# First attention of a ViT tower: features cut into 128 and 64 instead of 96 and 96

### What does this kernel compute?

```python
def ff(y):
    return jax.nn.gelu(y @ ff1_w + ff1_b) @ ff2_w + ff2_b      # 192 -> 768 -> 192

def sparse_attn(y):
    qkv = (y @ qkv_w + qkv_b).reshape(B, nW, WIN, 3, NH, dh)   # 192 -> 576
    q, k, v = (qkv[:, :, :, 0], qkv[:, :, :, 1], qkv[:, :, :, 2])
    scores = jnp.einsum('bwqhd,bwkhd->bwhqk', q, k) * dh ** (-0.5)
    a = jax.nn.softmax(scores, axis=-1)
    o = jnp.einsum('bwhqk,bwkhd->bwqhd', a, v).reshape(B, N, D)
    return o @ proj_w + proj_b

identity = x
x = ff(x)
x = sparse_attn(x) + identity
```

### What was edited?

The 192 features of `yt` are now a chunk of 128 partitions and one of 64. The chunk of 64 is kept for two token groups at once: partitions 0 to 63 hold it for the even tiles of 128 tokens, partitions 64 to 127 for the odd ones. In the feed-forward's second product the chunk of 128 takes the whole array; the chunk of 64 is computed with two products of 64 output columns by 256 tokens in the two column halves of TensorE. In the query, key and value products the chunk of 64 is contracted by products of 64 rows in the two row halves of TensorE, paired so that two neighbours write different banks; a semaphore of TensorE itself keeps the next pair behind the first. Output chunks of queries and keys remain 96 and 96. `qkv_sb` is loaded by four transfers in place of one, six small ScalarE copies near the start lay out the bias, and the second key chunk of half 0 moves ahead of the tasks `mixB` and `mixC`.

```diff
-    t += qkv(0)[2:3] + [("mixB", i) for i in range(3)] + [("mixC",)] + qkv(0)[3:]
+    t += qkv(0)[2:4] + [("mixB", i) for i in range(3)] + [("mixC",)] + qkv(0)[4:]
...
-        yt = sb("yt", [CH, CHUNKS, T])
+        yt_all = sb("yt", [128, CHUNKS, T])
+        yt = yt_all[0:CH]
...
+        def rest(h):
+            return yt_all[:, 1, h * HALF // 2:(h + 1) * HALF // 2]
+        def every_other(ap, r):
+            return ap.rearrange("p (i r t) -> p i r t", r=2, t=128)[:, :, r, :]
+        def group(r):
+            return slice(LOW * r, LOW * r + LOW)
...
-            sp.dma_start(qkv_sb[:], qkv_w).then_inc(s["dma_qkv"], 16)
+            def split_rows(dst, w, name):
+                n = 128 - CH
+                sp.dma_start(dst[0:CH, 0], w[:, 0]).then_inc(s[name], 16)
+                sp.dma_start(dst[CH:128, 0], w[0:n, 1]).then_inc(s[name], 16)
+                for r in range(2):
+                    sp.dma_start(dst[group(r), 1], w[n:CH, 1]).then_inc(s[name], 16)
+            split_rows(qkv_sb, qkv_w, "dma_qkv")
...
-                act.activation(yt[:, 1, half(h)], bank[0:CH, :], ACT.Identity, bias=cols_sb[0:CH, 13:14],
-                               scale=pw[0:CH, 13:14]).then_inc(s["yt1_ready"], 1)
+                act.activation(rest(h), bank[:, 0:HALF // 2], ACT.Identity, bias=ff2_bias[:, 1:2],
+                               scale=pw[:, 13:14]).then_inc(s["yt1_ready"], 1)
...
-                dve.tensor_scalar(yt[:, 0, half(h)], bank[0:CH, :], pw[0:CH, 13:14], cols_sb[0:CH, 12:13],
+                dve.tensor_scalar(yt_all[:, 0, half(h)], bank[:, :], pw[:, 13:14], ff2_bias[:, 0:1],
                                   ALU.mult, ALU.add).then_inc(s["yt0_ready"], 1)
...
-                        ins = pe.matmul(bank[0:CH, :], ff2_hl[:, b, m, CH * c:CH * c + CH], hh[:, a, m, half(h)],
-                                        start=n == 0, stop=n == len(by_weight) - 1)
+                        if c == 0:
+                            ins = pe.matmul(bank[:, :], ff2_hl[:, b, m, 0:128], hh[:, a, m, half(h)], **limits)
+                        else:
+                            for r in range(2):
+                                ins = pe.matmul(bank[group(r), 0:HALF // 2].rearrange("p (i t) -> p i t", t=128),
+                                                ff2_hl[:, b, m, 128:D], every_other(hh[:, a, m, half(h)], r), **limits)
...
+            def feature_pair(key, h):
+                blocks = [begin(key, h, c, ahead=c) for c in range(CHUNKS)]
+                first = D * "qk".index(key)
+                def main(c, **limits):
+                    pe.matmul(blocks[c][0:CH, :], qkv_sb[:, 0, first + CH * c:first + CH * c + CH], yt_all[:, 0, half(h)], **limits)
+                def main_half(c, r):
+                    pe.matmul(every_other(blocks[c][0:CH, :], r), qkv_sb[:, 0, first + CH * c:first + CH * c + CH],
+                              every_other(yt_all[:, 0, half(h)], r), start=False, stop=False)
+                def rest_of(c, r, **limits):
+                    return pe.matmul(every_other(blocks[c][0:CH, :], r), qkv_sb[group(r), 1, first + CH * c:first + CH * c + CH],
+                                     rest(h)[group(r)].rearrange("p (i t) -> p i t", t=128), **limits)
+                pe.wait_ge(s["yt0_ready"], h + 1)
+                main(0, start=True, stop=False)
+                pe.wait_ge(s["yt1_ready"], h + 1)
+                rest_of(0, 0, start=False, stop=False)
+                rest_of(1, 1, start=True, stop=False).then_inc(s["first_rest"], 1)
+                main_half(1, 1)
+                main_half(1, 0)
+                firsts[0] += 1
+                pe.wait_ge(s["first_rest"], firsts[0])
+                end(rest_of(0, 1, start=False, stop=True))
+                end(rest_of(1, 0, start=False, stop=True))
```

More of the change, by code:

```diff
@@ L180, in build_tower @@
         pj_hl = sb("pj_hl", [128, 2, FM, D], F16)
-        qkv_sb = sb("qkv_sb", [CH, CHUNKS, 3 * D])
+        qkv_sb = sb("qkv_sb", [128, CHUNKS, 3 * D])
         proj_sb = sb("proj_sb", [CH, CHUNKS, D])
+        ff2_bias = sb("ff2_bias", [128, CHUNKS])
         win_sb = sb("win_sb", [128, 2, 3 * D])
@@ L297, in build_tower @@
         task_done = sem("task_done")
-        for n in ["warm", "xtb_ready", "table_in", "vd_zero", "vdi_zero", "xr_ready", "mv_ready", "rstd_ready", "x1_ready", "x1p_ready", "xt_ready",
+        for n in ["warm", "first_rest", "ff2_bias_ready", "xtb_ready", "table_in", "vd_zero", "vdi_zero", "xr_ready", "mv_ready", "rstd_ready", "x1_ready", "x1p_ready", "xt_ready",
                   "x1hi_ready", "xs1_ready", "xs2_ready", "xs3_ready", "xn_ready", "xhi_ready", "xn3_ready", "wscale_ready",
@@ L481, in _ @@
             act.dma_start(const_sb[:], consts).then_inc(s["dma_const"], 16)
+            act.wait_ge(s["dma_cols"], 16)
+            act.activation(ff2_bias[0:CH, 0:1], cols_sb[0:CH, 2 * FM:2 * FM + 1], ACT.Copy).then_inc(s["ff2_bias_ready"], 1)
+            for first, to, c in ((0, 96, 0), (32, 0, 1), (64, 32, 1), (32, 64, 1), (64, 96, 1)):
+                act.activation(ff2_bias[to:to + 32, c:c + 1], cols_sb[first:first + 32, 2 * FM + 1:2 * FM + 2],
+                               ACT.Copy).then_inc(s["ff2_bias_ready"], 1)
             def stacked(stage, h, alone=True):
@@ L526, in feed_forward_out @@
                 bank = full(act, "ff2", h, 1)
-                act.activation(yt[:, 1, half(h)], bank[0:CH, :], ACT.Identity, bias=cols_sb[0:CH, 13:14],
-                               scale=pw[0:CH, 13:14]).then_inc(s["yt1_ready"], 1)
+                act.wait_ge(s["ff2_bias_ready"], 6)
+                act.activation(rest(h), bank[:, 0:HALF // 2], ACT.Identity, bias=ff2_bias[:, 1:2],
+                               scale=pw[:, 13:14]).then_inc(s["yt1_ready"], 1)
             def qk_out(h, between):
@@ L950, in feed_forward_out @@
                 bank = full(dve, "ff2", h, 0)
-                dve.tensor_scalar(yt[:, 0, half(h)], bank[0:CH, :], pw[0:CH, 13:14], cols_sb[0:CH, 12:13],
+                dve.wait_ge(s["ff2_bias_ready"], 6)
+                dve.tensor_scalar(yt_all[:, 0, half(h)], bank[:, :], pw[:, 13:14], ff2_bias[:, 0:1],
                                   ALU.mult, ALU.add).then_inc(s["yt0_ready"], 1)
@@ L1460, in spread @@
                 end(ins)
[L1462 to L1468, removed]
             def to_tokens(key, u, lhs, w, chunks, ready=lambda i, c: None):
@@ L1568, in ff2_features @@
                             pe.wait_ge(s["ff2w_ready"], 1)
-                        ins = pe.matmul(bank[0:CH, :], ff2_hl[:, b, m, CH * c:CH * c + CH], hh[:, a, m, half(h)],
-                                        start=n == 0, stop=n == len(by_weight) - 1)
-                    end(ins)
[L1573 to L1591, removed]
+                        limits = {"start": n == 0, "stop": n == len(by_weight) - 1}
+                        if c == 0:
[4 more added lines that the diff above has]
+                                                ff2_hl[:, b, m, 128:D], every_other(hh[:, a, m, half(h)], r), **limits)
@@ new lines, in ff2_features @@
+                    end(ins)
+            firsts = [0]
+            def feature_pair(key, h):
[20 more added lines that the diff above has]
+                end(rest_of(1, 0, start=False, stop=True))
@@ new lines, in value_pair, with area, main, rest_of @@
+            def value_pair(h):
+                banks_of = [begin("v", 2 * h + n, ahead=n) for n in range(2)]
+                def area(n, i):
+                    return banks_of[n][:, D * i:D * i + D]
+                def main(n, i, **limits):
+                    t = 4 * h + 2 * n + i
+                    pe.matmul(area(n, i), yt_all[:, 0, 128 * t:128 * t + 128], qkv_sb[:, 0, 2 * D:3 * D], **limits)
+                def rest_of(n, i, **limits):
+                    u = 2 * h + n
+                    return pe.matmul(area(n, i), yt_all[group(i), 1, 128 * u:128 * u + 128], qkv_sb[group(i), 1, 2 * D:3 * D],
+                                     **limits)
+                main(0, 0, start=True, stop=False)
+                main(0, 1, start=False, stop=False)
+                rest_of(0, 0, start=False, stop=False)
+                rest_of(1, 1, start=True, stop=False).then_inc(s["first_rest"], 1)
+                main(1, 0, start=False, stop=False)
+                main(1, 1, start=False, stop=False)
+                firsts[0] += 1
+                pe.wait_ge(s["first_rest"], firsts[0])
+                end(rest_of(0, 1, start=False, stop=True))
+                end(rest_of(1, 0, start=False, stop=True))
@@ L1604, in _ @@
             ff2_features(0, range(CHUNKS))
-            pe.wait_ge(s["dma_qkv"], 16)
+            pe.wait_ge(s["dma_qkv"], 64)
             def window_scores(h, pairs):
@@ L1657, in projection @@
                               lambda c: proj_sb[:, c, :], CHUNKS)
-            first_queries()
+            feature_pair("q", 0)
             pe.wait_ge(s["mixa_ready"], 1)
@@ L1665, in _ @@
             spread("win")
```

(13 more changed lines are left out.)

### What did one profiled run look like?

How to read it: one execution, slowest core, us unless ns; L and a number is a source line. 1 busy time by engine, 2 the same in 40 slices (tenths; PEclk the granted TensorE clock), 3 DMA queues, 4 the chain that set the end, 5 groups by cost and what they waited for, 6 DMA issues and landing times.

```text
span 254.2 us, 4466 instructions
## 1 busy us (share of the span) xinstructions
PE 202.6 (80%) x1737; PEld 133.1 (52%) x1737; DVE 202.7 (80%) x462; ACT 141.2 (56%) x209; POOL 44.3 (17%) x74
## 2 busy tenths in 40 slices
PE   7899999999999999798988572248397408698985
PEld 3897435447656998553767352112254104353864
DVE  1498999999689794769749999999898787789531
ACT  2015869162266775268533496989994382369420
POOL 6020200140110033020101400037201112262000
PEclk9999999999999999999999996557959855799999
DMA  6996203000000000000000000000000000000002
GB/s 240 415 367 183 93 0 95 0 1 3 0 0 1 3 3 3 3 0 0 3 0 0 5 0 0 3 0 0 1 0 3 0 0 4 0 0 3 31 10 86
DMA packets 4361, 9.88 MB, mean 39 GB/s; under 512 B 569, under 2 KB 2169, under 8 KB 4340
## 3 DMA queue, kind: packets, MB, share of 16 engines
q1 hardware_dynamic: 3908, 9.13, 10.2%
q10 hardware_dynamic: 432, 0.47, 0.6%
HBM read 8.81 MB, written 0.79 MB: 38 GB/s over the span
## 4 chain that ended last, share of the span: by engine, by line
PE 53%; DVE 29%; ACT 6%; issue 5%; POOL 3%; DMA 2%; SPq 0%; DVEq 0%; ACTq 0%; POOLq 0%
PE bank L1487 11%; PE bank L1476 10%; PE bank L1569 6%; PE bank L1466 4%; PE bank L1511 3%; DVE amc L1232 3%; DVE amc L1150 3%; PE bank L1791 2%; PE bank L1425 2%; PE bank L1622 2%; DMA x_sb<-in_x 2%; PE bank L1639 2%; DVE stats L787 2%; POOL pt L451 2%; PE bank L1458 1%
## 5 line engine op out<-in xcount | busy, mean ns | idle before, releaser
L1487 PE MATMUL bank<-xt,ff_hl 128*128 128x512 f16 x120 | 27.5, 379 | 0.8 <-issue 0.5
L510 ACT ACTIVATE pt<-bank,cols_sb,pw 128x512 f32<-128x512 f32 x24 | 18.1, 774 | 9.8 <-PE bank L1487 9.7
L1458 PE MATMUL bank<-const_sb,amc 128*128 128x128 f32 x19 | 5.0, 315 | 21.9 <-DVE amc L1345 9.0
L863 DVE SCALAR_TENSOR_TENSOR hh<-pt,pw,hh 128x512 f16<-128x512 f32 x24 | 17.0, 746 | 3.2 <-ACT hh L500 2.8
L1487 PEld LDWEIGHTS bank<-xt,ff_hl 128*128 128x128 f16 x120 | 11.4, 98 | 14.3 <-ACT xt L486 1.0
L1535 PE MATMUL bank<-wp_sb,x_sb 128*128 128x192 f32 x96 | 16.2, 328 | 1.4 <-DMA x_sb<-in_x 1.4
L1535 PEld LDWEIGHTS bank<-wp_sb,x_sb 128*128 128x128 f32 x96 | 15.5, 190 | 2.1 <-DMA wp_sb<-in_patch_w 1.1
L1569 PE MATMUL bank<-hh,ff_hl 128*96 128x512 f16 x72 | 16.1, 380 | 0.0
L1458 PEld LDWEIGHTS bank<-const_sb,amc 128*128 128x128 f32 x19 | 2.4, 140 | 25.5 <-DVE amc L1345 9.2
L1487 PE MATMUL bank<-xt,fc_hl 128*128 128x512 f16 x60 | 13.8, 379 | 1.3 <-ACT xt L491 1.3
L1476 PE MATMUL bank<-pj_hl,hh 128*128 128x192 f16 x144 | 12.5, 246 | 1.2 <-DVE hh L863 1.2
(11 more groups left out here) (267 smaller groups left out, 507.1 us busy)
## 6 DMA issues: line engine op xcount, KB each, us to landing
x_sb<-in_x SPq DMA_DIRECT2D x7, 384.0 KB, 8.3
wide_in<-in_ff_w SPq DMA_DIRECT2D x1, 768.0 KB, 7.8
wide_in<-in_w_fc SPq DMA_DIRECT2D x1, 768.0 KB, 4.3
out<-xr SPq DMA_DIRECT2D x4, 192.0 KB, 2.0
wp_sb<-in_patch_w SPq DMA_DIRECT2D x2, 288.0 KB, 3.8
wide_out<-in_ff_w SPq DMA_DIRECT2D x1, 576.0 KB, 10.5
win_sb<-in_w_in SPq DMA_DIRECT2D x1, 576.0 KB, 15.1
wide_out<-in_w_proj SPq DMA_DIRECT2D x1, 576.0 KB, 3.5
```

Source lines behind the costliest of these rows:

```text
L510: act.activation(g32[:, n % PAIRS, :], bank[:, :], ACT.Gelu_apprx_tanh, bias=bias[:, m:m + 1], scale=scale).then_inc(s["g_ready"], 1)
L863: dve.scalar_tensor_tensor(out=hh[:, 1, m, half(h)], in0=g32[:, n % PAIRS, :], scalar=up, in1=hh[:, 0, m, half(h)], op0=ALU.mult, op1=ALU. ...
L1458: ins = pe.transpose(bank[:, 128 * (j - a):128 * (j - a) + 128], amc[:, j:j + 1].to_broadcast([128, 128]), eye)
L1487: ins = pe.matmul(bank[:, :], w[:, z, c, 128 * m:128 * m + 128], xt[:, k, half(h)], start=n == 0, stop=n == len(products) - 1)
```

### How fast was the old version?

| what | value |
|---|---|
| time, median of 3 runs (lowest to highest) | 256.04 us (255.87 to 259.74) |
| profiled execution, its time | 256.09 us |
| profiled execution, its span | 254.2 us |
| TensorE (PE) busy, whole span | 202.6 us (80%) |
| VectorE (DVE) busy, whole span | 202.7 us (80%) |
| ScalarE (ACT) busy, whole span | 141.2 us (56%) |
| 40 to 50 us: PE, DVE, ACT busy | 10.00, 9.69, 5.43 us |
| 50 to 60 us | 10.00, 9.62, 5.37 us |
| 60 to 72 us | 12.00, 9.70, 3.17 us |
| 72 to 82 us | 10.00, 8.41, 6.84 us |
| 82 to 90 us | 7.85, 6.29, 5.16 us |

### What did the forecast say?

TensorE bounds the changed stretch, with VectorE nearly as full, so of about 7 us saved only 1.6 + 1.1 = 2.7 us is cashed: 256.0 - 2.7 = 253.3 us, range 251.2 to 255.6.

### Faster or slower?

Faster: a run takes 0.52% less time than it did.

The changed kernel takes 255.72 us (median of 22 executions, 254.06 to 260.45), the kernel before beside it 256.90 us (22 executions, 255.50 to 259.74). The ratio is 0.9948, with a 95% interval of 0.9924 to 0.9973: about 1.3 us faster (0.0052 x 256.9), within 0.7 to 2.0 us. The medians are over all executions; the ratio leaves out those more than 1.5% above the fastest of their kernel. The forecast was 253.3 us, 2.7 us faster, with a range of 251.2 to 255.6, and the median lies just outside it.

The account below looks back on a forecast made before the run.

Parts of the forecast that it names:

- The scores of half 0: Wait for ScalarE's read-out of the second key chunk; forecast to start at 57.9 instead of 59.55, 1.6 us earlier.
- The 64-chunk of the feed-forward: Second feed-forward product on TensorE: small tiles overlap, so 4.02 falls to about 2.1 us, twice, saving 3.8 us.
- The query and key pairs: TensorE row-half products, overlapping only in part: 0.6 us saved on each pair of 3.60 us, four times, 2.4 us.
- the values: Value products on TensorE: forecast to save 0.4 us, twice.
- The next bound: After half 0's scores: VectorE's mixing maxima, then scales, two weight splits, second key read-out at 80.57, scores of half 1.
- Its term of 1.1 us: VectorE's wait of 1.11 us before the mixing maxima, forecast to go because TensorE gets ahead of VectorE.
- The forecast idle time of TensorE: The further 4 us of TensorE's saving, forecast as idle time because the scores of half 1 follow VectorE.
- Behind that the gain is carried to the end: After the scores of half 1: the 2.7 us gained stays to the end, 256.0 - 2.7 = 253.3 us.
- The chance of 0.90: Whole kernel: chance that the time stays within 2%, beside 0.08 faster by over 2% and 0.02 slower.
- The rival: TensorE's small products: pairs do not overlap, each tile-shape switch drains the array, about 256.5 us; no separate chance given.

### Why was the prediction right in its direction and too large in its size?

The change makes the kernel 1.3 us faster (ratio 0.9948), and 2.7 were forecast. The main cause of the gain is the overlap of the feed-forward's half-width products in the two column halves of TensorE: with the same products in series, first all of one column half and then all of the other, the ratio is 0.9986, and at a mean clock of 0.898 that kernel takes 256.91 us, where one with the overlap (and a filled pause) takes 255.61. The gain is small because about half of TensorE's saving of 4.5 us becomes waiting time: up to 52 us the chain runs through VectorE, and behind 66 us through VectorE's weight work and ScalarE, and the scores of half 1 start only 2.1 us earlier.

Two steps failed. The scores of half 0 were to start 1.6 us earlier and start 0.7 us earlier, because the saving of the query, key and value products was put too high; and the gain at the scores of half 1 was to be carried to the end, where in the profiled execution 1.7 us of it were lost to a lower clock right behind the pause that the gain had made. In turn:

- The 64-chunk of the feed-forward was put at 2.1 us in place of 4.02. Right: 2.09 us, and 3.64 us when neighbours cannot overlap.
- The query and key pairs were to save 0.6 us each, the values 0.4 us for each half. This term was mis-sized. The pairs save 0.2 to 0.35 us, and the values lose 0.15. That two products in row halves overlap only in part was right: a row-half stretch of a pair takes 0.61 us, where the full array takes 0.86 for the same columns. What was left out is that the full-array stretch behind each change of tile shape takes 1.03 us in place of 0.86. With no row halves at all the kernel took 254.66 us at the clock at which the changed one took 254.54.

The Trainium skill, "TensorEngine Tiling (Array Packing)", section "Tiling Modes", says that a change of tiling mode drains the array. The trace is in line with that, by the 0.17 us that a full-array stretch of 256 columns costs extra between two row-half stretches.

- The scores of half 0 were to wait for ScalarE's read-out of the second key chunk and start 1.6 us earlier. They start 0.7 us earlier, behind TensorE's own work: the two pairs ahead of them are 0.25 us longer than forecast each and the values 0.55 us. TensorE also stands still for about 0.35 us around the gathering of the weight maxima, whose last VectorE reduction ends at 52.22 us; the key pair starts behind it, at 52.97. That wait was missed.
- The next bound was VectorE's mixing maxima and the weight splits ahead of the second key read-out. The path was right. Its term of 1.1 us came out as 1.4, since TensorE gets ahead: at the scores of half 1 the gain is 2.1 us where 2.7 were forecast. The forecast idle time of TensorE is there too, but 2.3 us of it up to 82 us where 4 were forecast, the last as a pause of 1.07 us.
- "Behind that the gain is carried to the end" counted the pause as free. In the profiled execution the granted clock fell to 0.50 at 82.6 us, 1.6 us after the pause, and the 24 transposes took 4.51 us in place of 2.84. With four dummy products in the pause they took 2.84 us at a clock of 1.00, and the ratio was 0.9910 in place of 0.9948, though the intervals overlap. A pause of 1.45 us made in the kernel before, by leaving out half of its last value products, cost it 0.54% although it did less work. The fall is not sure to come: with the same pause, unfilled, the changed kernel whose weights and biases come laid out in one transfer kept 1.00 in its profiled execution, and the transposes took 2.84 us. Over all executions the clock therefore counts for less than in that profile. Among those at the highest mean clock the gain is 1.6 us (254.54 against 256.17), so about 0.3 us of the missing 1.4 is the clock's by that comparison, and about 1 us by the kernel with the pause filled; both are estimates.

The clock here is seen at two levels, full and half (2.4 and 1.2 GHz), and at the lower one the 24 transposes took nearly twice as long, 5.33 us against 2.84 in the kernel before with the made pause. The Trainium skill, "TensorE: Matmul & The Clock Gate", section "Part 1: The HAM clock gate", says that the clock gate passes either all of the pulses or half of them, depending on how busy the engine has been. The two levels agree with the clock of 1.00 and 0.50 in these traces.

- Not foreseen, and not explained: the changed kernel starts about 0.7 us later, 7.72 us on average at the second part of x (five profiles) against 7.01 (three). The four transfers and the small copies are not seen to cause it: the changed products without them start at 7.68 us, and the products of before with them at 7.05. Whether they cost anything in the changed kernel is open; without them it took 254.77 us, a ratio of 0.9886, in six executions. The 2.1 us in the chain less this 0.7 is 1.4 us, near the 1.6 us between medians at the top clock.
- The chance of 0.90 for a change within 2% was well placed. The rival was that small products in pairs do not overlap at all and each change of tile shape drains the array, with a time near 256.5 us. It fell for the column halves (2.09 against 3.64 us). For the row halves the products do overlap, but hardly any of it is left in the time.

### What carries over to other kernels?

Half-size products paid here where each is a single pass and the same tile shape runs for a long stretch with the two halves in turn: 36 of them took 2.09 us in place of 3.64. They brought next to nothing where a float32 product is two passes and the shape changes every two to four instructions. Before counting TensorE's saving, look for the VectorE and ScalarE work that the next products wait for: of 4.5 us saved, 2.1 reached the scores of half 1. When a change makes TensorE wait where it used to work, do not count the pause as free: ask how long it is and what stands right behind it, since a lower clock would fall on that work, and try a few dummy products there.

### What did the runs show of the hardware that was not expected?

- A pause of 1.07 us, in a stretch where TensorE was otherwise busy, was followed by half the clock, from 82.6 to about 86 us, in the profiled execution of the changed kernel; a filled one was not. Another pause of 0.91 us at 47 to 48 us, in the same execution, was followed by no such fall.
- The same pause is not followed by a fall each time: with the same 1.07 us unfilled, the changed kernel with its weights and biases laid out ahead, in one transfer, kept a clock of 1.00 from 80 to 90 us in its profiled execution. At the top mean clock were 7 of 22 executions of the changed kernel, 7 of 10 with the pause filled, and 2 of 10 with the pause of 1.45 us made in the kernel before, where 15 of 33 were without it. So one profile shows what such a pause may cost, not how often.
- The mean clock of an execution does not tell where the clock fell: 0.906 was seen with a fall at 82.6 us and, in another kernel, with none there and one from about 139 to 146 us.
- In a row-half pair of float32 products four passes of 256 columns took 0.61 us, with the full array 0.86: a saving of three tenths, not of half.
